# The tokens of a tile turned by transposing DMA transfers instead of TensorE

## The edit

The four blocks of a tile are turned by four transposing DMA transfers of SyncE, from `tok16` to `tok_cols` in SBUF. They are issued when the tile's halves are ready and the up matmuls of the tile two before are done. The turn on TensorE, its PSUM banks and the copy on VectorE are gone. The first tile's transfers come behind SyncE's wait for the fourth gather and ahead of the load of `b2_rows`; those of the other tiles come behind it.

```diff
--- before.py
+++ after.py
@@ -216,7 +216,6 @@
         rank_ps, total_ps = psum[:, 0, 0:P], psum[:, 1, 0:P]
         chosen_ps = psum[:, 2, 0:4 * TP]
         hidden_ps = [[psum[:, 0, :], psum[:, 1, :]], [psum[:, 2, :], psum[:, 3, :]]]
-        tokc_ps = [psum[:, 4, 0:256].bitcast(F16), psum[:, 5, 0:256].bitcast(F16)]
         y_ps = [psum[:, 6, :], psum[:, 7, :]]
 
 
@@ -293,8 +292,7 @@
         row_in = [sem(f"row_in{u}") for u in range(4)]
         tok_step = sem("tok_step")
         tok_ready = sem("tok_ready")
-        tokc_done = sem("tokc_done")
-        tokc_ready = sem("tokc_ready")
+        tok_turned = [sem("tok_turned0"), sem("tok_turned1")]
 
         hidden_done = [sem("hidden_done0"), sem("hidden_done1")]
         gelu_ready = [sem("gelu_ready0"), sem("gelu_ready1")]
@@ -517,9 +515,21 @@
             sp.wait_ge(x1_ready, PAIRS)
             sp.dma_start(out.rearrange("b s d -> s b d"), rows[:, :, :]).then_inc(x1_stored, 16)
 
+            def turn_tokens(s, q):
+
+                sp.wait_ge(tok_ready, s + 1)
+                if s >= 2:
+                    sp.wait_ge(hidden_done[1], s - 1)
+                for j in range(2 * KC):
+                    sp.dma_start(tok_cols[:, q, P * j:P * (j + 1)], tok16[:, q, P * j:P * (j + 1)],
+                                 transpose=True).then_inc(tok_turned[q], 16)
+
             sp.wait_ge(row_in[3], 16)
+            turn_tokens(0, 0)
             sp.dma_start(b2_rows.rearrange("p e d -> p (e d)"),
                          b2.rearrange("e d -> (e d)").partition_broadcast(P)).then_inc(b2_in, 16)
+            for s in range(1, TILES):
+                turn_tokens(s, s % 2)
             for q in range(2):
                 sp.wait_ge(y_stored[q], 16 * ((TILES + 1 - q) // 2))
 
@@ -994,20 +1004,10 @@
             pe.wait_ge(route_ready, 1)
             pe.wait_ge(lo_ready, 2 * E)
 
-            def turn_tokens(s, q):
-                pe.wait_ge(tok_ready, s + 1)
-                if s >= 2:
-                    pe.wait_ge(tokc_ready, s - 1)
-                for j in range(2):
-                    for k in range(KC):
-                        last = nc.tensor.transpose(tokc_ps[q][:, P * (KC * j + k):P * (KC * j + k + 1)],
-                                                   tok16[:, q, D * j + P * k:D * j + P * (k + 1)], ident16[:])
-                last.then_inc(tokc_done, 1)
-
             def up(s, q, e, c):
 
                 if c == 0:
-                    pe.wait_ge(tokc_ready, s + 1)
+                    pe.wait_ge(tok_turned[q], 16 * 2 * KC * (s // 2 + 1))
                     if s >= 2:
                         pe.wait_ge(gelu_ready[1], s - 1)
                 n = 0
@@ -1047,7 +1047,6 @@
                 return pe.snap(expert_regs[s % 8], min_val=0, max_val=E - 1)
 
             load_experts(0)
-            turn_tokens(0, 0)
             for s in range(TILES + 2):
                 q = s % 2
                 if s < TILES:
@@ -1057,10 +1056,8 @@
                 for c in range(FC):
                     if s < TILES:
                         up(s, q, e_up, c)
-                    if c == FC // 2 and s + 1 < TILES:
-                        turn_tokens(s + 1, 1 - q)
-                        if s % 4 == 2:
-                            load_experts(s + 2)
+                    if c == FC // 2 and s + 1 < TILES and s % 4 == 2:
+                        load_experts(s + 2)
                     if s >= 2:
                         down(s - 2, q, e_down, c)
 
@@ -1400,7 +1397,7 @@
                 q = u % 2
                 dve.wait_ge(row_in[u], 4 * (s - u) + 16)
                 if not (isinstance(s, int) and s < 2):
-                    dve.wait_ge(tokc_done, s - 1)
+                    dve.wait_ge(tok_turned[q], 16 * KC * (s - q))
                 nc.vector.tensor_scalar(tok16[:, q, 0:D], row_ring[:, u, :], TOKEN_SCALE, None,
                                         ALU.mult).then_inc(tok_step, 1)
                 if has(s, 0, TILES - 4):
@@ -1408,12 +1405,6 @@
                 dve.wait_ge(tok_step, s + 1)
                 nc.vector.scalar_tensor_tensor(tok16[:, q, D:2 * D], row_ring[:, u, :], TOKEN_SCALE,
                                                tok16[:, q, 0:D], ALU.mult, ALU.subtract).then_inc(tok_ready, 1)
-
-            def token_cols(s, q):
-                dve.wait_ge(tokc_done, s + 1)
-                if not (isinstance(s, int) and s < 2):
-                    dve.wait_ge(hidden_done[1], s - 1)
-                nc.vector.tensor_copy(tok_cols[:, q, :], tokc_ps[q]).then_inc(tokc_ready, 1)
 
             def split_hidden(s, q, e, h):
                 dve.wait_ge(gelu_ready[h], s + 1)
@@ -1456,14 +1447,11 @@
                     split_hidden(s - 1, 1 - q, experts.of(u - 1), 1)
                 if has(s, 0, TILES - 2):
                     tokens(s + 2, (u + 2) % 4)
-                if has(s, 0, TILES - 1):
-                    token_cols(s + 1, 1 - q)
                 if has(s, 0, TILES):
                     split_hidden(s, q, experts.load(s, u), 0)
 
             tokens(0, 0)
             tokens(1, 1)
-            token_cols(0, 0)
             in_fours(dve, ffn, 4, TILES - 6, TILES + 3)
```

## What the kernel has to compute

```python
x = x + _L0_xattn_ref(_layernorm(x), ctx_1024, ctx_1024, igate_kernel, igate_bias, fgate_kernel, fgate_bias)
x = x + _L0_ffn_ref(_layernorm(x), switch_w, switch_b, w1, b1, w2, b2)

def _L0_ffn_ref(x, switch_w, switch_b, w1, b1, w2, b2):      # 2048 tokens of 256, E, F = 8, 1024
    t = x.reshape(-1, d)
    route_prob = jax.nn.softmax(t @ switch_w + switch_b, axis=-1)
    route_prob_max, routes = jnp.max(route_prob, axis=-1), jnp.argmax(route_prob, axis=-1)
    for e in range(n_experts):
        h = jax.nn.gelu(t @ w1[e] + b1[e])
        y = h @ w2[e] + b2[e]
        out = jnp.where((routes == e)[:, None], y, out)
    return (out * route_prob_max[:, None]).reshape(b, s, d)
```

## The kernel as it stood

| | us |
|---|---|
| median of 3 runs | 321.32 (320.46 to 322.94) |
| the profiled execution | 318.67 |
| its span | 316.9 |
| TensorE matmuls busy | 286.8 |
| VectorE busy | 244.6 |
| ScalarE busy | 181.5 |
| GpSimd busy | 139.0 |

### Profiler output for the unedited kernel

How to read it: one execution, slowest core, us unless ns; L and a number is a source line. 1 busy time by engine, 2 the same in 40 slices (tenths; PEclk the granted TensorE clock), 3 DMA queues, 4 the chain that set the end, 5 groups by cost and what they waited for, 6 DMA issues and landing times.

```text
span 316.9 us, 8221 instructions
## 1 busy us (share of the span) xinstructions
PE 286.8 (90%) x2414; PEld 200.4 (63%) x2414; DVE 244.6 (77%) x614; ACT 181.5 (57%) x353; POOL 139.0 (44%) x155
## 2 busy tenths in 40 slices
PE   7999888998979898878977999999999999999990
PEld 3997344644646565556434777777777777777750
DVE  4673575999999999976893677887887888878761
ACT  5565695999998996731200745544554554455430
POOL 7400043587356667053047215445445355242343
PEclk9999999999999999997999999999999999999996
DMA  6899499468641570103602412422213123212100
GB/s 146 297 365 340 126 331 300 144 207 290 216 137 43 186 226 28 43 33 131 200 2 81 170 35 35 66 36 38 55 27 46 41 35 45 32 20 27 19 10 0
DMA packets 30708, 36.52 MB, mean 115 GB/s; under 512 B 6016, under 2 KB 26688, under 8 KB 30544
## 3 DMA queue, kind: packets, MB, share of 16 engines
q1 hardware_dynamic: 23824, 29.80, 28.3%
q0 software_dynamic: 4416, 5.12, 9.9%
q10 hardware_dynamic: 2432, 1.11, 1.2%
HBM read 28.48 MB, written 8.45 MB: 117 GB/s over the span
## 4 chain that ended last, share of the span: by engine, by line
PE 57%; DVE 19%; issue 11%; DMA 5%; ACT 4%; SPq 1%; POOLq 1%; DVEq 0%; POOL 0%; ACTq 0%
PE psum L1016 21%; PE psum L1035 19%; PE psum L849 4%; DVE shared L1171 4%; DMA shared<-decay_dram 2%; PE psum L907 2%; PE psum L820 2%; PE psum L1003 2%; DVE shared L1376 2%; DVE shared L1236 1%; PE psum L933 1%; PE psum L836 1%; PE psum L924 1%; ACT weights L732 1%; ACT shared L700 1%
## 5 line engine op out<-in xcount | busy, mean ns | idle before, releaser
L804 ACT ACTIVATE shared<-psum,b_cols,gelu_scale 128x128 f32<-128x128 f32 x184 | 69.1, 456 | 82.9 <-PE psum L1016 82.9
L1016 PE MATMUL psum<-shared,weights 128*128 128x128 f16 x1104 | 93.3, 220 | 1.4 <-DVE shared L1416 1.2
L1016 PEld LDWEIGHTS psum<-shared,weights 128*128 x1104 | 77.6, 98 | 26.0 <-issue 3.1
L1035 PE MATMUL psum<-weights,shared 128*128 x368 | 87.6, 327 | 0.9
L641 POOL DMA_INDIRECT out_dram<-shared,scatter_now x23 | 41.3, 1795 | 65.8 <-DVE shared L1446 65.8
L586 POOL COPY shared<-weights 32x256 f32<-32x256 f32 x48 | 24.5, 511 | 41.9 <-PE psum L907 38.5
L1252 DVE SCALAR_TENSOR_TENSOR weights<-weights,weight_scale 128x2048 f16<-128x2048 f32 (+1 forms) x16 | 37.9, 2367 | 2.8 <-ACT weights L732 2.4
L924 PEld LDWEIGHTS psum<-shared 128*128 128x128 f32 x256 | 30.0, 192 | 9.5 <-issue 7.9
L1426 DVE SCALAR_TENSOR_TENSOR shared<-shared,hidden_scale 128x512 f16<-128x512 f32 x46 | 34.6, 751 | 1.6
L924 PE MATMUL psum<-shared 128*128 128x96 f32 x256 | 31.5, 276 | 3.6 <-DVE shared L1199 2.4
L732 ACT ACTIVATE weights<-weights,weight_scale 128x2048 f16<-128x2048 f32 (+1 forms) x16 | 32.0, 1998 | 4.6 <-DVE weight_scale L1266 4.6
(11 more groups left out here) (185 smaller groups left out, 374.2 us busy)
## 6 DMA issues: line engine op xcount, KB each, us to landing
weights<-in_L_ffn_w_dram SPq DMA_DIRECT2D x16, 1024.0 KB, 7.5
rows<-in_x_dram SPq DMA_DIRECT2D x8, 256.0 KB, 6.5
shared<-in_ctx_dram SPq DMA_DIRECT2D x8, 256.0 KB, 5.8
shared<-in_ctx_dram SPq DMA_DIRECT2D x16, 128.0 KB, 2.3
normed_dram<-shared SPq DMA_DIRECT2D x8, 256.0 KB, 2.2
out_dram<-rows SPq DMA_DIRECT2D x1, 2048.0 KB, 7.9
late_dram<-weights ACTq DMA_DIRECT2D x4, 256.0 KB, 5.8
shared<-late_dram SPq DMA_DIRECT2D x4, 256.0 KB, 7.3
```

The source lines that it names most:

```text
L804: ins = nc.scalar.activation(hidden[:, q, P * c:P * (c + 1)], hidden_ps[q][c // 4][:, P * (c % 4):P * (c % 4 + 1)], ACT.Gelu_apprx_tanh, b ...
L1016: last = nc.tensor.matmul(hidden_ps[q][c // 4][:, P * (c % 4):P * (c % 4 + 1)], part(e, w_at + F * k + P * c, P), tok_cols[:, q, P * (KC * ...
L1035: last = nc.tensor.matmul(out_, hid16[:, q, FC * P * j + P * c:FC * P * j + P * (c + 1)], w, start=(c == 0 and j == 0), stop=(c == FC - 1 ...
```

## Expected

TensorE was taken to bound the expert stage. 321.3 us less 4.8 for turns plus 6.5 at the start gave 323; slower transfers gave 338. Weighing both gave 328 us, range 321 to 358 us.

## Timing with the edit

Change in run time: +9.0%.

The changed kernel takes 350.68 us (348.46 to 352.76, 4 runs) against 321.14 us (320.46 to 322.94): the ratio is 1.0903, with a 95% interval of 1.0836 to 1.097. It is slower by 29.5 us. Its profiled execution took 352.76 us with a span of 351.0 us. A ratio here compares only executions in the faster of two states of the chip, so it can differ a little from the quotient of two medians.

A forecast was written before the change was run, and what follows sets the result against it.

The forecast's parts named there:

- TensorE bounds the stage, and removing 22 turns of 0.22 us gives 4.8 us: Expert stage: TensorE is busy 9.85 to 9.97 of every 10 us; 22 turns between other matmuls leave its path, 4.8 us.
- The VectorE copy gives nothing: Expert stage: the VectorE copy of 0.42 us goes, but TensorE did not wait for it after the first tile.
- SyncE's wait for the fourth gather delays the first tile's transfers to 8.1 us after the list of tokens, by which the rows are gathered, is ready: Stage start: SyncE first waits for the fourth gather, issued at 170.85 and landing 2.8 us later, about 173.7.
- Four transfers take 3.5 us, and the start loses 6.5 us: Stage start: four transfers take an estimated 3.5 us; first matmul 5 us late, third tile 6.5 us late.
- The second tile's transfers queue behind the 1 MB bias load until it lands: Stage start: tile 1's transfers wait behind the load, which lands in 7.9 us, near 182.5; its up work began at 176.46.
- If the four take 7.2 us, a step grows by 0.7 us and the kernel takes 338 us: Later tiles: two steps of about 5.8 us stretch by 1.4 us, 0.7 us for each of 21 tiles: 338 us.
- Both cases weighed: 328 us: Whole kernel: 323 us if four transfers fit a step, 338 us if they take 7.2 us; weighed to 328 us.
- The mild case: Later tiles: four transfers fit into one step of about 5.8 us, the rest costs nothing: 323 us.
- The DMA engines, a quarter busy, as the reason for slow landings: Expert stage: gathers and scatters already keep the DMA engines about a quarter busy, the reason to weigh both cases.

## Afterwards

### Why the prediction was right in direction and wrong in size

The main cause: the four transposing transfers of a tile leave SyncE one after the other, 1.23 us each, and the last one lands 2.8 to 4.9 us after its issue began. With two buffers for the turned columns this chain starts when the up work two tiles before ends, and has only one step to hide in. The way from that end to the start of the next up work in the same buffer took 7.8 us on average, and 5.8 us (median) where nothing waited. A step grew from 5.84 to 6.76 us (mean of 17 steps in the middle of the stage). With four buffers for the columns the kernel took 333.5 us, with plain copies in place of the transposing transfers 326.4 us, and with two transfers a tile 325.6 us, against 350.7 us.

- *TensorE bounds the stage, and removing 22 turns of 0.22 us gives 4.8 us.* The bound was right. The gain was mis-sized: with plain copies, for which nothing waited in the steady stretch, the time from the third to the last tile was 113.9 us against 116.8, so 2.9 us in 20 steps, 0.14 us each.
- *The VectorE copy gives nothing.* Nothing contradicts it: with the copy gone and no waits, the step is 5.70 us, a gain smaller than the TensorE slot alone.
- *SyncE's wait for the fourth gather delays the first tile's transfers to 8.1 us after the list of tokens, by which the rows are gathered, is ready.* Right: 179.48 - 171.41 = 8.1 us.
- *Four transfers take 3.5 us, and the start loses 6.5 us.* This step failed. They took 6.2 us (179.48 to 185.72), with 3.8 us for three issues before the last began. A gather's landing was taken as the price of four transfers, and the time for which each one holds the queue was not counted. The same 3.7 us for three issues come again for the second and third tile, and the first tile's up work ran at the lower clock (5.1 us against 4.2). The third tile was 11.4 us late. With the first two tiles turned by TensorE the time fell by 5.4 us.
- *The second tile's transfers queue behind the 1 MB bias load until it lands.* They did not: the load was issued at 184.53 and landed 6.4 us later, and their issues went out beside it from 185.15 on. The second tile's up work still waited 1.7 us for its columns.
- *If the four take 7.2 us, a step grows by 0.7 us and the kernel takes 338 us.* This is the mechanism that the runs show, and from the first issue to the landing the four took about 7.4 us. The size was too small. The way also holds the release ahead of the chain and the start of TensorE behind it, some 0.2 us, and without waits it would have been shorter than a step of before. Over the 20 steps to the last tile the loss is 19.7 us (133.6 - 113.9) and not 14.7, some 1.6 us of it in one tile's up work at the lower clock.
- *Both cases weighed: 328 us.* This decided the error. The mild case, 323 us, in which the four fit into a step, rested on the unpriced issue. Three issues of 1.23 us and the shortest landing measured, 2.3 us, come to 6.0 us, already above the 5.8 us. The measured time lies inside the stated range, but the loss was 29.5 us and not 7.
- *The DMA engines, a quarter busy, as the reason for slow landings.* Partly borne out, and open. The first tile's last transfer landed 2.35 us after its issue began, and in the steady stretch it took 2.8 to 4.9 us. With landings of 2.35 us the way would be some 6.3 us and a step would lose about 0.2 us in place of 1.0 (an estimate from these rows), so with quick landings most of the loss would be gone too. The scatters are not the main reason: without them the landings were 2.3 to 4.0 us. The gathers are the suspect. Of the first 17 tiles of the changed kernel the first and the fourth had no packet of GpSimd's queue under way during the last landing, and it took 2.3 us; the others had some, and took 2.6 to 4.5 us. No run leaves the gathers out. The opposite effect, transfers that slow the rest of the kernel by being there, was not found: with such transfers that nobody waits for beside the kernel before, the ratio was 0.9983.

The Trainium skill (VectorE: DVE Perf Modes, The three transpose paths) gives 1309 ns for a 128x128 block of bf16 by DMA and 390 ns on TensorE. The trace agrees with the first in size, as the time for which the queue is held (1.23 us); four turns on TensorE took a slot of 0.22 us in the stream of matmuls, far below the second. Four times 1309 ns is an estimate of 5.2 us by that page, and the four issues took 5.0 us.

### What to carry to other kernels

A small DMA has three prices: how long it holds the queue of the engine that issues it, how long it takes to land, and the wait that lets it start. Add the issue times of all but the last transfer of a tile to one landing, measured from its issue, and compare the sum with the time between the buffer's release and its next use. Here that was some 7.4 us against 5.8. That the issues alone, 5.0 us for a tile, fit into a step was not enough. When the sum is longer, more buffers give the steady loss back (17.1 us here), and fewer or cheaper transfers give back part of the start as well (25.1 us with half of them). Take the landing from a stretch with the same traffic: here it was 2.35 us at the quiet start and up to 4.9 us later.

### What the runs showed of the hardware

- A transposing transfer of a 128x128 block of 16 bits held SyncE's queue for 1.23 us, a plain copy of the same block for 0.60 us. Measured from the start of the issue to the landing, ahead of the first tile, they took 2.35 and 1.83 us. The difference, 0.52 us, is no more than that of the issues, 0.63 us, so no extra time for turning the data shows behind the issue.
- The Trainium skill (Advanced Engine Details and Errata, X-Bar Transpose (TRN2)) says that transposing DMAs are as fast as regular ones. The landings bear that out to about half a microsecond; the issues of this case, 1.23 against 0.60 us, do not, and with four blocks of 32 KB a tile they decided here.
- In the steady stretch the same transposing transfer landed 2.8 to 4.9 us after its issue began where TensorE waited for it, against 2.35 us at the start. Leaving out the scatters brought that to 2.3 to 4.0 us; whether the gathers are the reason was not tried.
- The third transfer behind a 1 MB load held the queue for 4.52 us once, against 1.23 us. In the changed kernel the four right behind the same load held it for 1.10 to 1.46 us, so the load alone does not explain it.
- TensorE stood still for 10.2 us at the start of the stage, and the granted clock was 0.51 in the 10 us in which it resumed. It fell once more, to 0.84 in the window from 300 to 310 us, after a window in which TensorE was busy for 7.2 us of 10.
